# A four-layer recurrent tower on one core: first steps reordered, betas gathered in step 1, sums of 64 columns, output products first in the last step

### What is the reference?

```python
x = embedding[tokens] + pos_enc[:S][None]          # B, S, D = 8, 256, 192
for l in range(4):                                 # the tower
    h = layernorm(x, g, b)
    u, v = split(h @ Win.T + b_in)
    uc = causal_depthwise_conv(u, convw) + convb   # 4 taps
    delta = softplus(uc @ Wd.T + bd)
    Bm, Cm = uc @ WB.T + bB, uc @ WC.T + bC
    hs = scan(h = h * exp(-delta) + uc * Bm)       # along s
    y = sum(hs * Cm, axis=-1)                      # one number per token
    x = x + (y * sigmoid(v)) @ Wout.T + bout
x = x + attention(layernorm(x))                    # gated linear attention
x = x + mixture(layernorm(x))                      # soft mixture of 32 experts
```

### What was edited?

In the first steps VectorE normalises chunk 0 ahead of its clears; the third norm, the split of `Wo`, the last placing and the split of the attention weights come later, and the preparation of the mixture's slots moves from step 0 to the last step (`i == STEPS`). The betas of layers 1 to 3 (products of the u weights and the norm's bias) are computed in step 1 from copies of the weights that are loaded early into memory not yet in use. Warm-up matmuls stand around the first transposes. `sums` becomes one group ahead of the output products, against a `ones` tile of 64 columns in place of one. In the last step the output products come before the transposes. ScalarE's and VectorE's weight splits are spread over other steps, `sig` has two buffers, and GpSimd's `bout` additions of steps 0 and 1 come behind the low halves of step 1.

```diff
+SUMW = 64
-        ones = sb("ones", [P, 2])
+        ones = sb("ones", [P, SUMW])
 # SyncE
-            sp.wait_ge(s["gat0"], 16 * TPC)
+            sp.wait_ge(s["gat1"], 16 * TPC)
             for k in "zo":
                 sp.dma_start(wst[k][:], A["w" + k][0]).then_inc(s["dw_" + k], 16)
-            sp.wait_ge(s["gat1"], 16 * TPC)
+            sp.wait_ge(s["ld_c"], 16)
+            for l in range(1, LAYERS):
+                sp.dma_start(early_u(l), A["wu"][l]).then_inc(s["ld_c"], 16)
 # GpSimd
             for i in range(STEPS):
+                if i == 0:
+                    low_conv(0)
+                    pool_rs(2)
+                    low_gate(0)
+                if i == 1:
+                    pool_rs(3)
+                    pl.wait_ge(s["pl_nb"], 4)
+                    low_conv(1)
+                    low_gate(1)
+                    add_bout(0)
+                    add_bout(1)
+                elif i >= 2:
                     low_gate(i)
                     low_conv(i)
+                    add_bout(i)
 # ScalarE
+            ac.wait_ge(s["dv_zero"], 11)
+            act_hi(ac, 0)
             act_w(ac, "z", 0)
-            act_ln(ac, 1)
-            act_w(ac, "o", 0)
-            ac.wait_ge(s["ld_aw"], 16)
-            ac.copy(awhi[:], awst[:]).then_inc(s["ac_aw"], 1)
...
+                if i == 1:
+                    act_w(ac, "o", 0)
+                if i == 2:
+                    ac.wait_ge(s["ld_aw"], 16)
+                    ac.copy(awhi[:], awst[:]).then_inc(s["ac_aw"], 1)
 # VectorE
+            norm_first(0)
             dv.memset(lim[0:MQ, :, 1:], EXP_M20).then_inc(s["pl_ac"], 1)
...
-            norm_first(0)
             norm_first(1)
+            dve_hlo(dv, 0)
             low_w(dv, "z", 0)
-            dve_hlo(dv, 0)
-            norm_first(2)
-            low_w(dv, "o", 0)
...
                 if i == 0:
-                    dv.wait_ge(s["pl_f"], 6)
-                    dv.tensor_scalar(slots1[:], slots1[:], rz1[:, 1:2], RD, ALU.mult, ALU.mult).then_inc(s["dv_phi"], 1)
+                    norm_first(2)
+                if i == 1:
                     place(3)
-                    dv.wait_ge(s["ac_aw"], 1)
-                    dv.tensor_tensor(awlo[:], awst[:], awhi[:].bitcast(F32), ALU.subtract).then_inc(s["dv_aw"], 1)
 # TensorE
+            def sums(k, tiles):
+                pe.wait_ge(s["dv_hc"], 2 * (k + 1))
+                for h in range(H2):
+                    for t in tiles:
+                        r = pe.matmul(MM[3][:, SUMW * t:SUMW * (t + 1)], hc[0:PH[h], k % 2, h, t * P:(t + 1) * P], ones[0:PH[h], :],
+                                      start=(h == 0 and t == tiles[0]), stop=(h == 1 and t == tiles[-1]))
+                return r
-                if i <= STEPS:
+                if i == STEPS:
+                    outs(i - 2, range(TPC))
+                if 2 <= i <= STEPS:
                     pe_tr(pe, i + 1)
                 if i == 0:
+                    warm(8)
+                    pe_tr(pe, 1)
+                    warm(6)
                 if 2 <= i:
                     k = i - 2
-                    sums((0, 1))
-                    [output products of the four tiles]
-                    sums((2, 3)).then_inc(s["pe_y"], 1)
+                    sums(k, range(TPC)).then_inc(s["pe_y"], 1)
+                    if i != STEPS:
+                        outs(k, range(TPC))
 # TensorE, in the z, B and C products
-                    if beta:
-                        pe_beta(pe, l + 1, 0)
+                    if i == 1:
+                        pe.wait_ge(s["ld_c"], 16 * LAYERS)
+                        for j in range(1, LAYERS):
+                            for n in range(3):
+                                r = pe_beta(pe, j, n)
+                        r.then_inc(s["pe_ph"], 1)
```

More of the change, by code:

```diff
@@ L76, in blocks @@
         keep["hf_at"] = at[0]
-        hf = sb("hf", [P, H2, CH])
+        sig1 = sb("sig1", [P, H2, CH])
         hlo = sb("hlo", [P, 2, CH], F32R)
@@ L105, in blocks @@
         uclo = sb("uclo", [P, 2, CH], F32R)
-        sig = sb("sig", [P, H2, CH])
+        sig = sb("sig", [P, H2, CH]), sig1
         sghi = sb("sghi", [P, 3, H2, CH], F32R)
@@ L192, in split, with early_u @@
             dv.tensor_tensor(hi[DB:P, 1, :], x[0:DB, 1, :], hi[0:DB, 1, :].bitcast(F32), ALU.subtract).then_inc(s[name], 1)
+        def early_u(l):
+            n = wst["u"].shape[2]
+            flat = xn2[:].rearrange("p t d -> p (t d)") if l == 3 else hc[:, l - 1].rearrange("p h s -> p (h s)")
+            return flat[:, 0:H2 * n].rearrange("p (h c) -> p h c", h=H2)
         @block.sync
@@ L216, in _, with add_beta, low_w @@
                 sp.dma_start(bout[:], A["bout"][l]).then_inc(s["dw_b"], 16)
[L217 to L222, removed]
+        def add_beta(dv, l0, l1, bank):
+            ub = pc[:, l0:l1, 0, UB:UB + 3]
+            return dv.tensor_tensor(ub, bank[:, 0:3 * (l1 - l0)].rearrange("p (l n) -> p l n", n=3), ub, ALU.add)
+        def low_w(dv, k, l, h0=0, h1=2):
             hi, lo = whi[k][l % 2], wlo[k][l % 2]
@@ L226, in low_w @@
                 dv.wait_ge(s["ac_w" + k], l + 1)
-                dv.tensor_tensor(lo[:], wst[k][:], hi[:].bitcast(F32), ALU.subtract).then_inc(s["lo_w" + k], 1)
+                r = dv.tensor_tensor(lo[:, h0:h1], wst[k][:, h0:h1], hi[:, h0:h1].bitcast(F32), ALU.subtract)
+                if h1 == H2:
+                    r.then_inc(s["lo_w" + k], 1)
             else:
@@ L276, in _ @@
             gather(3)
[L277 to L293, removed]
             def pool_lnx(a):
@@ L305, in low_gate @@
                 hi, lo = sghi[:, i % 3], sglo[:, i % 3]
-                pl.tensor_tensor(lo, sig[:, 0, :], hi[:, 0, :].bitcast(F32), ALU.subtract).then_inc(s["dv_sglo"], 1)
+                pl.tensor_tensor(lo, sig[p][:, 0, :], hi[:, 0, :].bitcast(F32), ALU.subtract).then_inc(s["dv_sglo"], 1)
                 pl.wait_ge(s["dv_sglo"], 2 * i + 1)
-                pl.tensor_tensor(hi[DB:P, 1, :], sig[0:DB, 1, :], hi[0:DB, 1, :].bitcast(F32), ALU.subtract).then_inc(s["dv_sglo"], 1)
+                pl.tensor_tensor(hi[DB:P, 1, :], sig[p][0:DB, 1, :], hi[0:DB, 1, :].bitcast(F32), ALU.subtract).then_inc(s["dv_sglo"], 1)
                 pl.wait_ge(s["dv_sglo"], 2 * i + 2)
@@ L317, in low_conv @@
                 pl.tensor_tensor(lo, uc[:, p, 0, :], hi[:, 0, :].bitcast(F32), ALU.subtract).then_inc(s["dv_uclo"], 1)
-                if i:
+                if i >= 2:
                     pool_rs(i + 2)
@@ L323, in low_conv, with add_bout @@
                 pl.wait_ge(s["dv_uclo"], 2 * i + 2)
-            for i in range(STEPS):
-                c, l, p = i % NC, i // NC, i % 2
-                if i:
+            def add_bout(i):
+                pl.wait_ge(s["ac_xn"], TPC * (i + 1))
+                pl.wait_ge(s["dw_b"], 16 * (i // NC + 1))
+                xx = X[:, TPC * (i % NC):TPC * (i % NC + 1), :]
+                pl.tensor_tensor(xx, xx, bout[:].unsqueeze(1).broadcast_to([P, TPC, D]), ALU.add).then_inc(s["bou"], 1)
+            for i in range(STEPS):
+                if i == 0:
+                    low_conv(0)
+                    pool_rs(2)
+                    low_gate(0)
+                if i == 9:
+                    pl.memset(iavg[:, 0:P], 0.0).then_inc(s["pl_f"], 1)
+                    pl.wait_ge(s["pl_f"], 1)
+                    pl.affine_select(out=iavg[:, 0:P], in_=iavg[:, 0:P], compare_op=ALU.not_equal, fill=1.0, base=0,
+                                     pattern=[[-1, P]], channel_multiplier=1).then_inc(s["pl_f"], 1)
+                    pl.wait_ge(s["pl_f"], 2)
+                    avg = iavg[:, P:]
+                    pl.memset(avg, 1.0 / MN).then_inc(s["pl_f"], 1)
+                    pl.wait_ge(s["pl_f"], 3)
+                    pl.affine_select(out=avg, in_=avg, compare_op=ALU.is_ge, fill=0.0, base=0,
+                                     pattern=[[-MN, NS // MN]], channel_multiplier=1).then_inc(s["pl_f"], 1)
+                    pl.wait_ge(s["pl_f"], 4)
+                    pl.affine_select(out=avg, in_=avg, compare_op=ALU.is_ge, fill=0.0, base=MN - 1,
+                                     pattern=[[MN, NS // MN]], channel_multiplier=-1).then_inc(s["pl_f"], 1)
+                if i == 1:
[6 more added lines that the diff above has]
+                elif i >= 2:
@@ L328, in _ @@
                     low_gate(i)
                     low_conv(i)
[L330 to L336, removed]
+                    add_bout(i)
+            pl.wait_ge(s["dv_phi"], 2)
@@ L337, in clamp @@
+            pl.tensor_tensor(rz1[:, 1:2], rz1[:, 0:1], mhalf[:, 0:1], ALU.pow).then_inc(s["pl_f"], 1)
             def clamp(a):
@@ L503, in _ @@
         def _(ac):
+            ac.wait_ge(s["pads"], 3)
+            ac.activation(spare[:], ones[:, 0:1], ACT.Sigmoid)
             ac.wait_ge(s["ld_c"], 16)
@@ L532, in _ @@
                                       ).then_inc(s["ac_tap"], 1)
-                    if i >= 1:
```

(179 more changed lines are left out.)

5 lines of the change are left out of this document (removed).

### What does the profiler show before the change?

How to read it: one execution, slowest core, us unless ns; L and a number is a source line. 1 busy time by engine, 2 the same in 40 slices (tenths; PEclk the granted TensorE clock), 3 DMA queues, 4 the chain that set the end, 5 groups by cost and what they waited for, 6 DMA issues and landing times.

```text
span 691.8 us, 11800 instructions
## 1 busy us (share of the span) xinstructions
PE 616.2 (89%) x4212; PEld 538.2 (78%) x4212; DVE 451.8 (65%) x1067; ACT 372.3 (54%) x944; POOL 290.0 (42%) x286
## 2 busy tenths in 40 slices
PE   1467999999999999898888888889899999999997
PEld 1356887888788788777878777757788999999997
DVE  6698998899889888667765655355676333333334
ACT  1676766666676667346655787553575322222220
POOL 5885676667666755545745221222000011111110
PEclk9988999999999999999999999999999999999999
DMA  5600010001000000000000100152300699999973
GB/s 130 175 2 2 1 64 11 1 2 63 11 2 1 7 0 1 1 0 1 1 1 19 51 2 1 59 141 109 149 2 2 169 296 312 319 323 312 328 242 109
DMA packets 24066, 59.23 MB, mean 86 GB/s; under 512 B 5496, under 2 KB 13040, under 8 KB 24008
## 3 DMA queue, kind: packets, MB, share of 16 engines
q1 hardware_dynamic: 19616, 53.70, 24.1%
q0 software_dynamic: 4128, 4.57, 3.0%
q10 hardware_dynamic: 264, 0.20, 0.1%
HBM read 53.70 MB, written 1.57 MB: 80 GB/s over the span
## 4 chain that ended last, share of the span: by engine, by line
PE 56%; DVE 19%; ACT 9%; POOL 7%; issue 6%; DMA 2%; SPq 0%; DVEq 0%; ACTq 0%; POOLq 0%
PE mm L184 12%; PE mm L1781 8%; PE op L1799 7%; PE mm L1787 5%; PE op L184 5%; DVE uc L799 4%; PE mm L949 4%; ACT xn L395 2%; PE tp L896 2%; POOL nb L268 1%; PE op L1767 1%; DVE YN L1530 1%; DVE hs L843 1%; PE op L1769 1%; DVE sl2T L1605 1%
## 5 line engine op out<-in xcount | busy, mean ns | idle before, releaser
L1396 POOL DMA_DIRECT2D oall<-osb x30 | 20.8, 694 | 174.7 <-DVE osb L1618 174.7
L1626 DVE SCALAR_TENSOR_TENSOR ac<-mm,b1b,gl 128x128 f32<-128x128 f32 x128 | 36.0, 344 | 87.7 <-ACT gl L1493 87.7
L799 DVE SCALAR_TENSOR_TENSOR uc<-u,pc,uc 128x512 f32<-128x512 f32 (+1 forms) x96 | 77.9, 825 | 18.1 <-ACT uc L530 15.9
L1493 ACT ACTIVATE gl<-mm,b1b 128x128 f32<-128x128 f32 x128 | 36.5, 367 | 97.7 <-PE mm L1787 97.7
L395 ACT ACTIVATE xn<-X,nb,rs 128x192 f32<-128x192 f32 x80 | 37.3, 538 | 62.3 <-POOL nb L268 62.3
L184 PE MATMUL mm<-uchi,whi_z 128*128 128x512 f32 (+1 forms) x160 | 66.2, 414 | 5.2 <-ACT dec L569 5.2
L184 PE MATMUL mm<-uchi,wlo_z 128*128 128x512 f32 (+1 forms) x160 | 63.7, 398 | 0.0
L1781 PE MATMUL mm<-sl2T,w1b 128*128 128x128 f32 x512 | 62.5, 275 | 0.0
L1781 PEld LDWEIGHTS mm<-sl2T,w1b 128*128 128x128 f32 x512 | 61.2, 192 | 0.3
L306 POOL TENSOR_TENSOR sglo<-sig,sghi 128x512 fp32r<-128x512 f32 x16 | 23.6, 1478 | 65.5 <-ACT sghi L545 65.4
L1799 PE MATMUL op<-w2b,ac 128*128 128x192 f32 x256 | 50.2, 339 | 0.2 <-DVE ac L1626 0.2
(11 more groups left out here) (287 smaller groups left out, 1691.1 us busy)
## 6 DMA issues: line engine op xcount, KB each, us to landing
w1b<-w SPq DMA_DIRECT2D x32, 768.0 KB, 8.7
w2b<-w SPq DMA_DIRECT2D x32, 384.0 KB, 4.8
wsl<-wsl SPq DMA_DIRECT2D x8, 576.0 KB
b2b<-b SPq DMA_DIRECT2D x32, 96.0 KB, 6.9
oall<-osb POOLq DMA_DIRECT2D x30, 96.0 KB, 7.4
wst_z<-wz SPq DMA_DIRECT2D x4, 576.0 KB, 4.4
wst_u<-wu SPq DMA_DIRECT2D x4, 384.0 KB, 3.6
out<-X SPq DMA_DIRECT2D x8, 192.0 KB, 2.3
```

Of the source, the lines that this page charges most:

```text
L799: dv.scalar_tensor_tensor(out=o, in0=u[r, p, h, :, k:k + S], scalar=pc[r, l, h, W1 + k - 1:W1 + k], in1=o, op0=ALU.mult, op1=ALU.add).then ...
L1493: ac.activation(gl[:, n % 2, c, :], MM[2 * (n % 2) + 1][:, c * P:(c + 1) * P], ACT.Gelu_apprx_tanh, bias=b1b[:, k, HID // P + c:HID // P + ...
L1626: dv.scalar_tensor_tensor(out=ac2[:, n % 2, c, :], in0=MM[2 * (n % 2)][:, c * P:(c + 1) * P], scalar=b1b[:, k, c:c + 1], in1=gl[:, n % 2, ...
```

### How long did it take before?

| | before |
|---|---|
| median of 3 runs | 697.78 us |
| profiled execution, its own time | 693.57 us |
| its span | 691.8 us |
| mean granted TensorE clock | 0.985 |
| TensorE busy, 0 to 20, 20 to 40, 40 to 60 us | 3.12, 9.69, 14.77 us |
| granted clock there | 1.00, 0.91, 0.76 |
| TensorE, VectorE busy, 80 to 120 us | 38.29, 36.79 us |
| TensorE, VectorE busy, 280 to 300 us | 17.25, 13.13 us |

### What was predicted before the run?

VectorE's queue was taken to bound the start-up, TensorE the sixteen steps with VectorE close behind. Terms of -10 - 3.8 - 4 + 1, about -17 us, take 697.8 to 681 us, range 672 to 690.

### What happened to the run time?

New time over old: 0.9835, so faster.

The changed kernel takes 684.79 us (median of four runs, 683.24 to 686.59) against 698.04 us for the kernel before beside it: ratio 0.9835, 95% interval 0.9806 to 0.9864, 13.3 us faster. In the two traces the span falls from 691.8 to 683.1 us, 8.7 us.

The account below looks back on a forecast made before the run.

Parts of the forecast that it names:

- The start-up: Up to the second step's convolution, bound by VectorE's queue in program order: second convolution starts about 10 us earlier.
- GpSimd's work beside the second convolution: Second convolution took 9.41 us against 4.55 for the first; part may come back, but nothing was added for it.
- The steps: The sixteen steps, 15.6 us each, bound by TensorE with VectorE close behind; terms of 3.8 and 4 us won.
- the betas that leave three steps: In three steps, nine pairs of products at 0.42 us leave TensorE: 3.8 us won.
- a residual that begins sooner: In the steps, sums ahead of output products make y ready sooner: 4 us won of 15.9 us of TensorE waits.
- The betas were not free where they went: Betas of three layers now stand in the second convolution's step; no cost was added, set against a faster convolution.
- the slot work: Moving the slot work into the last step costs about 1 us.
- the output products' move: Last step, output products ahead of the transposes: the prediction's sum has no term for it.
- The sums of 64 columns: In the steps, the sums' 64 columns in place of one were taken as free.

### Why was the prediction right on the time, and wrong in three of its terms?

**The main cause.** The change is 13.3 us faster (698.04 to 684.79 us) because of both ends of the tower. At the start VectorE reaches the first convolution at 24.04 us in place of 32.51; with its old order put back the kernel lost 4.3 us (689.10 us) where the weight loads were moved too, and 9.4 us (694.20 us) where they were not. At the end the output products of step 14 run while TensorE would wait for the normalised rows; with them alone put back it lost 4.4 us (689.21 us). The traces show a lead (how much earlier the same operation starts than in the kernel before) of 9.9 us at the second convolution, and 4.2 us more between the sixteenth convolution and the residual of step 14. Of the 9.9 us the order and the loads make 4.6; the rest, from the work that was taken out of the way of the first two convolutions among others, was not taken apart by any run.

**The start-up: the size was right, its survival was not.** The forecast was a second convolution 10 us earlier, and it came 9.9 us earlier. The sum then carried these 10 us to the end, and that is a step that failed: the lead fell from 8.8 to 2.8 us between the third and fourth convolutions. The main cause is that GpSimd's two `bout` additions, moved behind the low halves, now ran beside the third convolution, which took 9.59 us in place of 4.54. With the additions moved ahead it took 4.60 us and the kernel 679.69 us, 5.1 us less. The 2.48 us split of the attention weights, taken out of the start-up, also came back here, ahead of the fourth convolution. The forecast did see that GpSimd's work beside the second convolution had cost time before, but not that it would move to the third. The changed kernel's chain of waits there shows the taps, one to a row but for one row of two:

```profile
53.88 2.41 DVE uc L826
...
56.31 2.21 DVE uc L826
...
58.54 2.45 DVE uc L826 x2
...
61.02 1.68 DVE uc L826
```

and GpSimd's timeline what ran beside them:

```profile
53.89 4.07 POOL L324 TENSOR_TENSOR X<-X,bout 128x768 f32<-128x768 f32 x2
58.66 1.78 POOL L301 TENSOR_TENSOR sglo<-sig,sghi 128x512 fp32r<-128x512 f32 x1 [0.71 <-ACT sghi L571]
60.52 1.62 POOL L303 TENSOR_TENSOR sghi<-sig,sghi 64x512 fp32r<-64x512 f32 x1
```

A tap alone takes about 0.76 us in this kernel; four of these six took 1.7 to 2.4 us, each with one of these GpSimd operations beside it. The Trainium skill, on the page "SBUF — State Buffer", in the section "Who interferes with whom", says that a VectorE instruction with two inputs in SBUF contends with a GpSimd instruction that reads SBUF; this trace agrees, with those taps. It need not be VectorE that pays: with the additions moved ahead, VectorE placed chunk 3 beside them in 0.97 us, against 0.96 us without them, and the two additions took 4.65 us together in place of 4.07.

**The steps: of two terms, the larger failed.** The forecast took 3.8 us for the betas that leave three steps, 1.3 us each, and 4 us for a residual that begins sooner, both on the ground that TensorE bounds a step. From the fourth to the sixteenth convolution the changed kernel gained 2.2 us, and all of it in the two steps there that lost their betas: from one convolution to the next they took 16.73 and 16.71 us before and 15.63 and 15.62 us after, 1.1 us less each. (The third such step is the one between the third and fourth convolutions, where the lead was lost; and weight splits moved out of and into these steps as well, which no run takes apart.) The other ten steps sum to nothing, so of the 4 us for the residual nothing is left. TensorE did bound most steps before: it had 11.4 to 14.2 us of the chain in three steps of a layer. Once it has less to do, a loop of VectorE, GpSimd and ScalarE binds, as it had in one step of a layer already, and the shortest steps take 15.6 us in both kernels. TensorE's weight loads wait longer for the normalised rows than before, not less: 17.9 us against 10.5 in the same window, 90 to 265 us. (Of the 15.9 us of such waits that the forecast counted on, 5.0 lie behind 265 us, in the last step and behind the tower.) And four more products a step, an estimated 13.6 us of TensorE, cost only 3.3 us (688.09 us).

**The betas were not free where they went.** In the changed kernel's chain of waits:

```profile
41.44 6.62 PE op L943 x36
48.05 4.14 PE mm L185 x10
```

All 36 instructions stand ahead of the third step's u products. The forecast put them at nothing, set off against a faster second convolution, which did come (6.74 us in place of 9.41); no run here took them away, so what they cost at the end is open.

**The last step: the sign was wrong.** The forecast charged 1 us for the slot work that moves there, and put the output products' move at nothing. Before, they stood between the transposes and the residual and took 4.03 us from 288.82 us on, at an average granted clock of 0.61 (288 to 292 us), against 2.41 us in a step at full clock; ahead of those transposes TensorE had waited 2.75 us for the normalised rows. After, they run ahead of the transposes at full clock, in the time of that wait. The measured worth of their move is 4.4 us; what the slot work costs there was not measured by itself.

**The sums of 64 columns** were taken as free, and are: sixteen instructions take 2.0 us in one group (55.23 to 57.20 us), against 1.05 and 1.07 us for the two groups of eight with one column before.

**The sum.** 10 + 3.8 + 4 - 1 was 17 us, and 13.3 came: too much kept from the start-up and the steps, nothing for the last step. The total fell into the range by luck: terms cancelled, and a third of the gain lies in none of them. The traces account for 8.7 us (9.9 won, 7.1 lost by the fourth convolution, 2.2 over the steps, 4.2 in the last step, 0.5 lost after). The other 4.6 us lie in timed runs of before at a mean clock of 0.972 to 0.978, where both of its traces, and its two shortest timed runs (692.89 and 692.91 us), had 0.985; where in the kernel, no trace shows.

### What carries over to other kernels?

A start that is won early counts only as far as it can be followed: put the starts of one recurring operation of both traces side by side, and the step that gives the lead back stands out. Before counting a bound engine's work as gain, look for the loop that binds next; here it bound one step in four already, and the shortest step stayed at 15.6 us. And work on GpSimd that is off the path should not stand beside VectorE's long operations on the path: moving two additions away from the convolution, into a stretch where GpSimd idled, won 5.1 us without changing what they compute.

### What did the runs show of the hardware?

The clock fell while the profile showed TensorE busy without a gap; its last idle time had ended at 39.18 us, after 1.03 us of waiting. TensorE's timeline in the changed kernel at the betas, products of a single column:

```profile
41.27 3.70 PE L943 MATMUL op<-pc,hc 128*128 128x1 f32 x24
44.90 3.15 PE L943 MATMUL op<-pc,xn 128*128 128x1 f32 x12
```

and its windows there (columns: window, length, busy us of TensorE, its weight load, VectorE, ScalarE, GpSimd with counts, granted clock, DMA share, GB/s):

```profile
42.00:45.00 3.00, 3.00 (x21) 2.85 (x20) 2.97 (x11) 2.20 (x3) 0.42 (x2) 0.97 0.00 0
45.00:48.00 3.00, 3.00 (x13) 2.91 (x13) 2.93 (x2) 0.01 (x1) 2.88 (x3) 0.50 0.00 0
48.00:51.00 3.00, 3.00 (x8) 1.93 (x8) 1.41 (x3) 2.26 (x5) 2.80 (x3) 0.50 0.00 0
```

The first 24 took 0.154 us each (3.70 / 24), the last 12 took 0.26 us each (3.15 / 12) at 0.50 of full speed, 1.2 GHz, and the C and u products behind them ran at it too, to about 51 us. The clock stood at 0.50 from 48 to 51 us as well in the three runs that changed only the last step, the steps' products or the additions. Why it fell no run shows; a busy row alone does not say that the clock will hold.
